# Expert weights split by ScalarE and VectorE between the rows of a tile instead of by GpSimd, and raw weights asked for one expert sooner

## The chip, the cores and the metric

One core of one Trainium2 chip runs the whole program in one launch. The metric is the device time in microseconds (us). A time is the median of several executions; a profile is one execution of its own, taken by the hardware profiler.

## The reference, cut to what matters

The program computes two transformer layers over 8 x 512 = 4096 tokens of width 256 in float32. The change touches only the last part, the mixture of experts of the second layer:

```python
gate = softmax(xt @ Wg + bg);  _, idx = top_k(gate, 2)
sel = one_hot(idx, 8).sum(axis=1) > 0
for e in range(8):
    h = relu(xt @ W1[e] + b1[e])        # 256 -> 1024
    y = h @ W2[e] + b2[e]               # 1024 -> 256
    out = out + sel[:, e:e + 1] * y
```

Each token counts for its two chosen experts alone. `W1[e]` and `W2[e]` together are 2 MB.

## The kernel before

Four stages run one after the other: `stage_f`, `stage_a`, `stage_b` and `stage_c`. The first two are the first layer, `stage_b` is the second layer's attention, the gate and the sorting of tokens by expert into the table `rows`; it also splits the weights of expert 0. `stage_c`, where the whole change lies, runs the experts.

**Products.** TensorE (PE) multiplies in the reduced type `float32r`. To keep float32 accuracy each operand is held as a high part (the value rounded to `float32r`) and a low part (value minus high part), and `product` (L99 to L103) makes three matmuls: low x high, high x low, high x high. So the weights of an expert have to be split before PE may use them: a cast makes `w_hi` from `raw`, a subtract makes `w_lo` from `raw` and `w_hi`. An expert's weights are 128 partitions x 4096 columns; they are split in 4 chunks of 1024 columns (`CHUNKS`, `CHUNK`).

**Tiles.** A tile is 256 token rows of one expert. How many tiles an expert has is known only at run time and is read by every engine from the table `trips` (`tiles_of`, L1718, a load from SBUF to a register); here the eight experts have 7, 5, 3, 7, 1, 1, 9 and 3 tiles, 36 in all. For a tile, SP loads the rows into `x_t` (`load`, L1733, which waits until the previous rows have been used), PE transposes them into `pX` (L1756), ScalarE (ACT) makes `xT_hi` (`x_high`), VectorE (DVE) makes `xT_lo` (`x_low`). Then the 1024 hidden columns are done in 8 rows m of 128. For each m, PE runs `up` (6 matmuls), ACT two ReLUs (`h` and `h_hi`), DVE the subtract `h_lo`, and PE `down` (6 matmuls), which stands `LAG` = 3 rows behind `up`. The `up` of m writes one of 4 banks `pU`. PE waits for `h_lo` before each `down`. The transposes of the next tile stand inside a tile, after m = 5, so a tile is 100 matmuls. At the end DVE adds the bias (`y`, L1840), after waiting for `y_free`, and GpSimd (POOL) adds the 256 rows to the output by two indirect DMAs (`send`), waits until they have landed (`settle`) and then gives `y` free (`y_free`).

**Order of each engine.** Every engine has its own instruction list, written out by hand, and runs it in order; waits are on semaphores. Two of them matter here.

POOL splits the weights ahead of use. Expert 1 is split whole at the start of expert 0. While expert e runs, POOL splits expert e + 2: one chunk per tile, cast before `send` and subtract after it, before `settle`; what is left of the 4 chunks after the expert's last tile follows in a loop of its own (L1898), from `rest` to 4. `rest` is the number of tiles, but at most 3, so every expert has at least one such chunk. PE waits for `splits` before each expert.

SP asks for the raw weights. Three raw buffers hold experts e, e + 1 and e + 2 (`RW` = 3). Raw weights of experts 1 and 2 are asked for by ACT after the first `x_high`, with the bias rows `b2_row` (1 MB) between them; DVE waits for `b2_row` before its first `h_lo`. SP asks for expert e + 2 at the start of expert e, from e = 1 on (L1740 to L1744).

Of the kernel before, what the change touches and what calls it, by code (L numbers as in the profile page):

```python
# [43 lines left out]
NE = 8  # L44
# [15 lines left out]
class Stage:  # L60
# [17 lines left out]
    def sem(self, name):  # L78
        s = self.lasting(name)
        self.cleared.append(s)  # L80
        return s
# [1585 lines left out]
def stage_c(nc, weights, b1, b2, rows, out, dispatch):  # L1667

    with ExitStack() as ctx:
        st = Stage(nc, ctx, "c")
        sb, sem = st.sb, st.lasting
# [23 lines left out]
        b2_in = sem("b2_in")  # L1698
        raw_in = [sem(f"raw_in{i}") for i in range(RW)]
        w_step = sem("w_step")  # L1700
        splits = sem("splits")
        x_in = sem("x_in")
        x_free = sem("x_free")
# [13 lines left out]
        def tiles_of(eng, e):  # L1717
            return eng.value_load(trips[0:1, e:e + 1], min_val=1, max_val=MAX_TRIPS)  # L1718
# [4 lines left out]
        def load_weights(eng, e):  # L1723
            eng.dma_start(raw[e % RW][:], weights[e * P:(e + 1) * P, :]).then_inc(raw_in[e % RW], 16)

        def seen(eng, s, n):
            eng.wait_ge(s, n)
            eng.sem_clear(s)

        with nc.Block() as block:  # L1730
            @block.sync
            def _(sp):
                def load(at):  # L1733
                    seen(sp, x_free, 1)
                    sp.dma_start(x_t[:], rows[bass.ds(at, TILE), :].rearrange("(t p) d -> p t d", p=P)).then_inc(x_in, 16)

                sp.dma_start(b1_c[:], b1).then_inc(b1_in, 16)
                sp.sem_inc(x_free, 1)
                for e in range(NE):
                    if e >= 1 and e + 2 < NE:  # L1740

                        if e >= 2:
                            sp.wait_ge(splits, e - 1)
                        load_weights(sp, e + 2)  # L1744
                    with sp.Fori(0, tiles_of(sp, e)) as i:
                        load(row_of(e, i))
                load(0)

            @block.tensor
            def _(pe):  # L1750
                def transposes():

                    seen(pe, x_in, 16)
                    for c in range(KC):
                        for t in range(TB):
                            last = nc.tensor.transpose(pX[c][:, t * P:(t + 1) * P], x_t[:, t, c * P:(c + 1) * P], ident[:])  # L1756
                        last.then_inc(xT_done, 1)

                def up(w, m):
                    for c in range(KC):  # L1760
                        last = product(nc, pU[m % RH][:], w_hi[w][:, c * FF + m * P:c * FF + (m + 1) * P],
                                       w_lo[w][:, c * FF + m * P:c * FF + (m + 1) * P], xT_hi[:, c, :],
                                       xT_lo[:, c, :], c == 0, c == KC - 1)
                    last.then_inc(up_done[m % RH], 1)

                def down(w, m):
                    seen(pe, h_lo_done[m % RH], 1)
                    cols = slice(KC * FF + m * D, KC * FF + (m + 1) * D)
                    for t in range(TB):
                        ts = slice(t * P, (t + 1) * P)  # L1770
                        last = product(nc, pY[t][:], h_hi[:, m % RH, ts], h_lo[:, m % RH, ts], w_hi[w][:, cols],
                                       w_lo[w][:, cols], m == 0, m == MC - 1)
                        if m == MC - 1:
                            last.then_inc(down_done, 1)

                transposes()
                for e in range(NE):
                    w = e % RW
                    if e:
                        pe.wait_ge(splits, e)  # L1780
                    with pe.Fori(0, tiles_of(pe, e)):
                        seen(pe, xT_lo_done, KC)
                        for m in range(MC):
                            up(w, m)
                            if m >= LAG:
                                down(w, m - LAG)
                            if m == MC - 3:
                                transposes()
                        for m in range(MC - LAG, MC):
                            down(w, m)  # L1790

            @block.scalar
            def _(act):
                def x_high():
                    for c in range(KC):
                        act.wait_ge(xT_done, c + 1)
                        nc.scalar.copy(xT_hi[:, c, :], pX[c][:]).then_inc(xT_hi_done, 1)
                    act.sem_clear(xT_done)
                    act.sem_inc(x_free, 1)

                x_high()
                load_weights(nc.scalar, 1)
                act.dma_start(b2_row[:], b2).then_inc(b2_in, 16)
                load_weights(nc.scalar, 2)
                act.wait_ge(b1_in, 16)
                for e in range(NE):
                    with act.Fori(0, tiles_of(act, e)):
                        for m in range(MC):
                            seen(act, up_done[m % RH], 1)
                            for dst in (h, h_hi):  # L1810
                                nc.scalar.activation(dst[:, m % RH, :], pU[m % RH][:], ACT.Relu,  # L1811
                                                     bias=b1_c[:, e, m:m + 1]).then_inc(relu_done[m % RH], 1)
                        x_high()

            @block.vector
            def _(dve):
                def x_low():
                    for c in range(KC):
                        dve.wait_ge(xT_hi_done, c + 1)
                        if c == KC - 1:  # L1820
                            dve.sem_clear(xT_hi_done)
                        nc.vector.tensor_tensor(xT_lo[:, c, :], pX[c][:], xT_hi[:, c, :],
                                                ALU.subtract).then_inc(xT_lo_done, 1)

                x_low()
                dve.sem_inc(y_free, 1)
                dve.wait_ge(b2_in, 16)
                for e in range(NE):
                    with dve.Fori(0, tiles_of(dve, e)):
                        for m in range(MC):  # L1830
                            seen(dve, relu_done[m % RH], 2)
                            nc.vector.tensor_tensor(h_lo[:, m % RH, :], h[:, m % RH, :], h_hi[:, m % RH, :],  # L1832
                                                    ALU.subtract).then_inc(h_lo_done[m % RH], 1)
                        x_low()
                        seen(dve, y_free, 1)
                        for t in range(TB):
                            dve.wait_ge(down_done, t + 1)
                            if t == TB - 1:
                                dve.sem_clear(down_done)
                            nc.vector.tensor_tensor(y[:, t, :], pY[t][:], b2_row[:, e, :], ALU.add).then_inc(y_done, 1)  # L1840

            @block.gpsimd
            def _(pool):
# [27 lines left out]
                def settle():  # L1871
# [4 lines left out]
                        pool.sem_clear(s)  # L1876
                    pool.sem_inc(y_free, 1)

                for e in range(NE):
                    ahead = e + 2 < NE  # L1880
                    if e == 0:
                        pool.wait_ge(raw_in[1], 16)
                        for c in range(CHUNKS):
                            split_high(1, c * CHUNK)
                            split_low(1, c * CHUNK)
                        pool.sem_inc(splits, 1)
                    if ahead:
                        pool.wait_ge(raw_in[(e + 2) % RW], 16 * (1 + (e + 2) // RW - ((e + 2) % RW == 0)))
                    with pool.Fori(0, tiles_of(pool, e)) as i:
                        load_ids(row_of(e, i))  # L1890
                        if ahead:
                            split_high(e + 2, (i % CHUNKS) * CHUNK)
                        send()
                        if ahead:
                            split_low(e + 2, (i % CHUNKS) * CHUNK)
                        settle()
                    if ahead:
                        with pool.Fori(pool.value_load(rest[0:1, e:e + 1], min_val=1, max_val=CHUNKS - 1), CHUNKS) as i:  # L1898
                            split_high(e + 2, i * CHUNK)
                            split_low(e + 2, i * CHUNK)  # L1900
                        pool.sem_inc(splits, 1)


def rope_tables():
# [121 lines left out]
```

## Time and profile before

| what | us |
| --- | --- |
| median of 3 runs | 2240.65 (2240.03 to 2241.81) |
| profiled execution | 2242.25 |
| its span, first to last instruction | 2240.6 |
| `stage_c` on PE, first to last matmul of the tiles | 1746.76 to 2232.6 |

Over the span PE is busy 1922.1 us (86%), DVE 1301.0 (58%), ACT 895.0 (40%) and POOL 1328.1 (59%), and the mean granted clock of TensorE is 0.940. Times inside the span are counted from its first instruction. "Idle" is the time in which an engine ran nothing just before an instruction, and the name behind an arrow is what ended that wait; "issue" means that nothing which the profile shows was waited for. Instructions that only handle registers, branches, semaphores or the issue of a DMA are not counted as busy. Matmul ends are modelled, and spans on POOL are rough.

### The profile page before, as it was taken

Reading aid. Unit: us, or ns where it says so; the run is one execution under the profiler, and the core shown is the slowest. Engines: PE = TensorE matmul, PEld = TensorE weight load, DVE = VectorE, ACT = ScalarE, POOL = GpSimd, SP = SyncE. Lnnn points to the kernel's source line nnn. Section 1 sums busy time; section 2 is a strip of 40 time slices with the busy share of each in tenths; the row PEclk is TensorE's granted clock in tenths of the full one; section 3 lists DMA queues with packets and bytes.
Section 4 is the critical chain, followed back from the end, with each engine's and each line's share of the span. In section 5 each row is a group of like instructions: output and inputs, shape, how many; then the busy total and the mean of one; then the engine's idle time right before and its main releaser. Section 6 shows DMA issues by size and latency. Waiting matters only on the chain. (4 is left out here: it accounts for less than half of the span.)

```text
span 2240.6 us, 35323 instructions
## 1 busy us (share of the span) xinstructions
PE 1922.1 (86%) x12804; PEld 1333.1 (59%) x12804; DVE 1301.0 (58%) x1857; ACT 895.0 (40%) x1536; POOL 1328.1 (59%) x860
## 2 busy tenths in 40 slices
PE   5777649999999999999999964888885699998798
PEld 4666524454454545454454533666764699998798
DVE  6666436666656565666656523676663466565343
ACT  4554324433434343433434212333321355554454
POOL 2333228886868687887878632544544566666533
PEclk9888869999999999999999977999997899999899
DMA  3212231323222231323232213122213433323122
GB/s 102 75 56 75 86 106 40 76 48 95 57 67 69 50 93 34 95 48 95 57 85 58 57 29 126 32 70 77 61 57 105 133 81 81 77 51 107 29 45 42
DMA packets 81606, 158.63 MB, mean 71 GB/s; under 512 B 14496, under 2 KB 63520, under 8 KB 75552
## 3 DMA queue, kind: packets, MB, share of 16 engines
q1 hardware_dynamic: 66464, 133.40, 21.2%
q0 software_dynamic: 14592, 18.40, 5.0%
q10 hardware_dynamic: 432, 5.24, 0.6%
q8 instruction: 76, 1.25, 0.2%
q14 instruction: 42, 0.34, 0.1%
HBM read 80.84 MB, written 44.17 MB: 56 GB/s over the span
## 5 line engine op out<-in xcount | busy, mean ns | idle before, releaser
L916 ACT ACTIVATE a_pr<-a_pT 128x1024 f32<-128x1024 f32 x256 | 262.1, 1024 | 432.4 <-PE a_pT L739 432.4
L949 POOL TENSOR_TENSOR a_total<-a_total,a_pr 128x1024 f32<-128x1024 f32 x128 | 321.0, 2507 | 149.9 <-ACT a_pr L916 149.5
L821 DVE TENSOR_REDUCE a_row_max<-a_pG 128x2 f32<-128x1024 f32 x256 | 309.2, 1220 | 148.7 <-PE a_pG L713 148.6
L1832 DVE TENSOR_TENSOR c_h_lo<-c_h,c_h_hi 128x256 fp32r<-128x256 f32 x288 | 213.0, 757 | 195.0 <-ACT c_h_hi L1811 176.9
L752 PE MATMUL a_pA<-a_pr,a_v 128*64 128x512 f32 x1024 | 277.0, 619 | 0.1
L1811 ACT ACTIVATE c_h<-c_pU,c_b_c 128x256 f32<-128x256 f32 x288 | 138.8, 482 | 235.1 <-PE c_pU L103 234.5
L949 POOL TENSOR_TENSOR a_total<-a_pr 128x1024 f32<-128x1024 f32 x64 | 151.7, 2370 | 59.7 <-ACT a_pr L916 59.5
L930 POOL TENSOR_TENSOR a_by_cos<-a_by_cos,a_swapped 128x1024 f32<-128x1024 f32 x64 | 155.1, 2424 | 46.3 <-DMA a_swapped<-a_by_sin 46.2
L815 DVE TENSOR_TENSOR a_by_sin<-a_pG,a_sin 128x1024 f32<-128x1024 f32 x64 | 78.4, 1225 | 141.9 <-PE a_pG L103 136.9
L937 POOL TENSOR_TENSOR a_qk_lo<-a_by_cos,a_qk_hi 128x1024 fp32r<-128x1024 f32 x64 | 158.9, 2483 | 2.3 <-ACT a_qk_hi L886 2.3
L1868 POOL DMA_INDIRECT out_x<-c_y,c_ids x72 | 114.7, 1593 | 41.4 <-DVE c_y L1840 22.7
L1811 ACT ACTIVATE c_h_hi<-c_pU,c_b_c 128x256 fp32r<-128x256 f32 x288 | 138.0, 479 | 0.0
L713 PEld LDWEIGHTS a_pG<-a_qk_hi 64*128 64x128 f32 x512 | 46.1, 187 | 150.4 <-issue 89.6
L770 PE MATMUL a_pG<-a_wo,a_att 128*128 128x256 f32 x512 | 119.9, 389 | 15.0 <-DVE a_att L842 15.0
L713 PE MATMUL a_pG<-a_qk_hi 64*128 64x512 f32 x512 | 121.3, 491 | 10.9 <-ACTq L897 6.4
L101 PE MATMUL c_pY<-d_w_hi,c_h_lo 128*128 128x256 f32 x368 | 107.0, 291 | 19.5 <-DVE c_h_lo L1832 18.8
L101 PE MATMUL c_pU<-c_xT_hi,d_w_lo 128*128 128x256 f32 x368 | 109.4, 297 | 12.2 <-remote 11.0
L886 ACT CAST a_qk_hi<-a_by_cos 128x1024 fp32r<-128x1024 f32 x64 | 67.1, 1048 | 126.7 <-POOL a_by_cos L930 126.7
L770 PEld LDWEIGHTS a_pG<-a_wo,a_att 128*128 128x128 f32 x512 | 96.1, 192 | 34.9 <-issue 19.3
L734 PE MATMUL a_pT<-a_qk_hi,a_qk_lo 64*128 64x512 f32 x512 | 113.1, 436 | 1.3 <-ACT a_pr L916 1.0
L273 POOL TENSOR_TENSOR f_base<-f_x_t,f_xn 128x1024 f32<-128x1024 f32 x8 | 18.9, 2363 | 151.2 <-SPq L96 151.2
L739 PE MATMUL a_pT<-a_neg_max,a_ones 64*128 64x512 f32 x512 | 108.3, 417 | 0.0
(248 smaller groups left out, 5072.7 us busy)
## 6 DMA issues: line engine op xcount, KB each, us to landing
a_swapped<-a_by_sin SPq DMA_DIRECT2D x256, 128.0 KB, 2.3
a_inv_by_head<-mid_inverses SPq DMA_DIRECT2D x32, 512.0 KB, 6.0
c_x_t<-mid_rows SPq DMA_DIRECT2D x37, 272.0 KB, 2.8
mid_latents<-f_c_parts SPq DMA_DIRECT2D x8, 1024.0 KB, 3.9
a_latent_parts<-mid_latents SPq DMA_DIRECT2D x8, 1024.0 KB, 7.2
d_raw<-in_weights SPq DMA_DIRECT2D x3, 2048.0 KB, 8.4
c_raw<-in_weights SPq DMA_DIRECT2D x3, 2048.0 KB, 8.1
f_x_t<-in_x SPq DMA_DIRECT2D x8, 512.0 KB, 3.9
```

The lines of the kernel that those rows point to most:

```text
L101: nc.tensor.matmul(out, l_lo, r_hi, start=start, stop=False, **kw)
L713: last = nc.tensor.matmul(pair[:, h, :], qk_hi[rows, u % RQ, 0, t * P:(t + 1) * P], qk_hi[rows, u % RQ, 1, :], start=True, stop=True)
L752: last = nc.tensor.matmul(pA[64 * h:64 * h + 64, :], v[:, t, p, h, :], pr[:, n % RP, h, :], start=(t == 0), stop=(t == NT - 1))
L770: last = nc.tensor.matmul(pair[:, 0, 0:D], att[:, (NP * b + p) % RA, ts], wo[:, p * D:(p + 1) * D], start=(p == 0), stop=(p == NP - 1))
L821: nc.vector.reduce_max(row_max[:, u % 2, :, t], pair[:], AX.X).then_inc(read, 1)
L916: nc.scalar.activation(pr[:, n % RP, :, :], pT[:], ACT.Exp, scale=SCALE).then_inc(exp_done, 1)
L930: nc.gpsimd.tensor_tensor(by_cos[:, u % 2, :, :], by_cos[:, u % 2, :, :], swapped[:], ALU.add).then_inc(rope_done, 1)
L937: nc.gpsimd.tensor_tensor(qk_lo[:, u % RQ, :, :], by_cos[:, u % 2, :, :], qk_hi[:, u % RQ, :, :], ALU.subtract).then_inc(qk_lo_done, 1)
L949: nc.gpsimd.tensor_tensor(total[:, u % 2, :, :], before, pr[:, n % RP, :, :], ALU.add).then_inc(summed, 1)
L1811: nc.scalar.activation(dst[:, m % RH, :], pU[m % RH][:], ACT.Relu, bias=b1_c[:, e, m:m + 1]).then_inc(relu_done[m % RH], 1)
L1832: nc.vector.tensor_tensor(h_lo[:, m % RH, :], h[:, m % RH, :], h_hi[:, m % RH, :], ALU.subtract).then_inc(h_lo_done[m % RH], 1)
L1868: pool.indirect_dma_start(out=out, out_offset=bass.IndirectOffsetOnAxis(ap=ids[:, t:t + 1], axis=0), in_=y[:, t, :], in_offset=None, compu ...
```

## The change

The splitting of experts 3 to 7 leaves POOL. While expert e (1 to 5) runs, ACT casts and DVE subtracts for expert e + 2 in halves of a chunk, 512 columns each: ACT casts after its ReLUs of m = 1 and m = 4, DVE subtracts after its `h_lo` of m = 2 and m = 5. The chunks left after an expert's last tile are done in a loop on ACT and DVE, half by half: ACT casts a half, DVE subtracts it, DVE waits for its own subtract and gives `cast_seen`, and only then ACT goes on. POOL keeps experts 1 and 2, during expert 0. SP asks for the raw weights of e + 3 at the start of expert e, e = 0 included, ahead of that expert's rows.

```diff
+        def wait_split(eng, e):
+            if e in (1, 2):
+                eng.wait_ge(pool_splits, e)
+            elif e > 2:
+                eng.wait_ge(splits, e - 2)
+        def wait_raw(eng, e):
+            eng.wait_ge(raw_in[e % RW], 16 * (e // RW + (e % RW > 0)))
+        def left_of(eng, e):
+            return eng.Fori(eng.value_load(rest[0:1, e:e + 1], min_val=1, max_val=CHUNKS - 1), CHUNKS)
+        def by_engines(e):
+            return e >= 1 and e + 2 < NE
+        def piece(e, i, half):
+            return e % RW, bass.ds((i % CHUNKS) * CHUNK + half * CHUNK // 2, CHUNK // 2)
...
 @block.sync
                 for e in range(NE):
-                    if e >= 1 and e + 2 < NE:
-                        if e >= 2:
-                            sp.wait_ge(splits, e - 1)
-                        load_weights(sp, e + 2)
+                    if e + 3 < NE:
+                        wait_split(sp, e)
+                        load_weights(sp, e + 3)
                     with sp.Fori(0, tiles_of(sp, e)) as i:
                         load(row_of(e, i))
 @block.tensor
-                    if e:
-                        pe.wait_ge(splits, e)
+                    wait_split(pe, e)
 @block.scalar
+                def cast(e, i, half):
+                    w, at = piece(e, i, half)
+                    nc.scalar.copy(w_hi[w][:, at], raw[w][:, at]).then_inc(cast_done[half], 1)
...
+                    if by_engines(e):
+                        wait_raw(act, e + 2)
                     with act.Fori(0, tiles_of(act, e)) as i:
                         for m in range(MC):
...
+                            if by_engines(e) and m in (1, 4):
+                                cast(e + 2, i, m // 4)
                         x_high()
+                    if by_engines(e):
+                        with left_of(act, e) as i:
+                            for half in range(2):
+                                cast(e + 2, i, half)
+                                seen(act, cast_seen, 1)
 @block.vector
+                def split_low(e, i, half):
+                    w, at = piece(e, i, half)
+                    seen(dve, cast_done[half], 1)
+                    nc.vector.tensor_tensor(w_lo[w][:, at], raw[w][:, at], w_hi[w][:, at], ALU.subtract).then_inc(low_done, 1)
...
+                            if by_engines(e) and m in (2, 5):
+                                split_low(e + 2, i, m // 5)
                         x_low()
+                        if by_engines(e):
+                            seen(dve, low_done, 2)
...
+                    if by_engines(e):
+                        with left_of(dve, e) as i:
+                            for half in range(2):
+                                split_low(e + 2, i, half)
+                                seen(dve, low_done, 1)
+                                dve.sem_inc(cast_seen, 1)
+                        dve.sem_inc(splits, 1)
 @block.gpsimd
...
                     with pool.Fori(0, tiles_of(pool, e)) as i:
                         load_ids(row_of(e, i))
-                        if ahead:
-                            split_high(e + 2, (i % CHUNKS) * CHUNK)
+                        if e == 0:
+                            split_high(2, (i % CHUNKS) * CHUNK)
                         send()
-                        if ahead:
-                            split_low(e + 2, (i % CHUNKS) * CHUNK)
+                        if e == 0:
+                            split_low(2, (i % CHUNKS) * CHUNK)
                         settle()
```

## Rows read from the trace of the kernel before

**Rows 1.** Windows: stretch, length, PE, PEld, DVE, ACT, POOL busy, PEclk, DMA, GB/s.
```profile
1746.76:1846.08 99.32, 89.89 (x700) 87.97 (x701) 60.76 (x83) 48.89 (x126) 61.46 (x46) 0.92 0.41 112
1846.08:1860.30 14.22, 12.46 (x102) 12.06 (x102) 9.17 (x13) 6.93 (x18) 9.49 (x7) 1.00 0.25 40
1860.30:2040.64 180.34, 171.95 (x1403) 168.13 (x1401) 113.55 (x169) 97.17 (x252) 115.70 (x90) 0.99 0.37 89
2040.64:2126.09 85.45, 65.53 (x500) 64.25 (x501) 38.63 (x61) 34.98 (x90) 54.66 (x39) 0.88 0.20 32
2126.09:2232.60 106.51, 106.51 (x902) 106.38 (x900) 44.51 (x109) 62.39 (x162) 37.15 (x36) 1.00 0.28 44
```

**Rows 2.** Tile c_h_lo on DVE: count, duration ns min/median/max; whole run, then 2126:2232.
```profile
L1832 DVE TENSOR_TENSOR c_h_lo<-c_h,c_h_hi x288: 409/426/3910, 1758.7 to 2231.1; 128x256 fp32r<-128x256 f32 x144
...
L1832 DVE TENSOR_TENSOR c_h_lo<-c_h,c_h_hi x72: 424/426/492, 2128.1 to 2231.1; 128x256 fp32r<-128x256 f32 x72
```

**Rows 3.** Timeline of POOL, 2065 to 2079: start, length, instruction, [idle before it].
```profile
2065.18 1.24 POOL L1847 CAST d_w_hi<-d_raw  x1 [1.39 <-issue]
...
2069.53 1.04 POOL L1847 CAST d_w_hi<-d_raw  x1 [0.51 <-POOL d_w_lo L1852]
2070.80 2.34 POOL L1852 TENSOR_TENSOR d_w_lo<-d_raw,d_w_hi  x1 [0.24 <-POOL d_w_hi L1847]
...
2078.91 0.79 POOL L1857 DMA_DIRECT2D c_ids_f<-mid_rows  x1 [1.67 <-issue]
```

**Rows 4.** Timeline of PE at three long stalls: the matmul that ends each.
```profile
1975.82 0.38 PE L101 MATMUL c_pY<-d_w_hi,c_h_lo 128*128 128x256 f32 x1 [2.22 <-DVE c_h_lo L1832]
...
2078.38 0.58 PE L101 MATMUL c_pU<-c_xT_hi,d_w_lo 128*128 128x256 f32 x1 [11.03 <-remote]
...
2114.45 0.57 PE L101 MATMUL c_pY<-d_w_hi,c_h_lo 128*128 128x256 f32 x1 [6.80 <-DVE c_h_lo L1832]
```

**Rows 5.** Windows over two stretches of half clock.
```profile
1976.89:1980.30 3.41, 3.41 (x19) 3.41 (x18) 0.88 (x3) 0.84 (x2) 2.03 (x3) 0.50 0.02 0
2110.01:2120.25 10.24, 5.80 (x27) 5.81 (x28) 2.52 (x7) 1.04 (x3) 3.86 (x5) 0.50 0.21 25
```

**Rows 6.** Chain of work at the start of stage_c: start, length, what.
```profile
1741.61 2.82 DMA c_x_t<-mid_rows
...
1746.29 11.28 DMA c_b_row<-in_e_b
```

**Rows 7.** SP's timeline at 1819, then DMA issues (last number: us from issue to landing).
```profile
1819.29 0.38 SPq L1735 DMA_DIRECT2D c_x_t<-mid_rows  x1
1819.88 0.35 SPq L1724 DMA_DIRECT2D d_raw<-in_weights  x1
...
d_raw<-in_weights SPq DMA_DIRECT2D x1, 2048.0 KB, 8.2
...
b_x_t<-mid_x SPq DMA_DIRECT2D x3, 512.0 KB, 10.5
```

**Rows 8.** Lines: one cast and one subtract of 128x512, count, busy us, mean ns.
```profile
L1556 ACT CAST b_wq_hi<-b_raw_q 128x512 fp32r<-128x512 f32 x1 | 0.6, 619 | 3.8 <-DMA b_thresholds<-in_thresholds 3.8
...
L1458 DVE TENSOR_TENSOR b_wq_lo<-b_raw_q,b_wq_hi 128x512 fp32r<-128x512 f32 x1 | 0.7, 693 | 2.6 <-ACT b_wq_hi L1556 2.6
```

**Rows 9.** Timelines of DVE, ACT and PE about 2197.11, where expert 7 begins.
```profile
2194.00 0.42 DVE L1832 TENSOR_TENSOR c_h_lo<-c_h,c_h_hi 128x256 fp32r<-128x256 f32 x1 [1.44 <-ACT c_h_hi L1811]
...
2196.86 0.88 DVE L1840 TENSOR_TENSOR c_y<-c_pY,c_b_row 128x256 f32<-128x256 f32 x2 [0.34 <-PE c_pY L103]
2199.19 0.43 DVE L1832 TENSOR_TENSOR c_h_lo<-c_h,c_h_hi 128x256 fp32r<-128x256 f32 x1 [1.45 <-ACT c_h_hi L1811]
...
2198.21 0.48 ACT L1811 ACTIVATE c_h<-c_pU,c_b_c 128x256 f32<-128x256 f32 x1 [2.38 <-PE c_pU L103]
2198.59 0.47 ACT L1811 ACTIVATE c_h_hi<-c_pU,c_b_c 128x256 fp32r<-128x256 f32 x1
...
2197.11 0.39 PE L101 MATMUL c_pU<-c_xT_hi,c_w_lo 128*128 128x256 f32 x1
```

More of the change, by code:

```diff
@@ L1700, in stage_c @@
         w_step = sem("w_step")
+        cast_done = [sem(f"cast_done{i}") for i in range(2)]
+        cast_seen = sem("cast_seen")
+        low_done = sem("low_done")
+        pool_splits = sem("pool_splits")
         splits = sem("splits")
@@ L1806, in _ @@
                 for e in range(NE):
-                    with act.Fori(0, tiles_of(act, e)):
+                    if by_engines(e):
+                        wait_raw(act, e + 2)
+                    with act.Fori(0, tiles_of(act, e)) as i:
                         for m in range(MC):
@@ L1828, in _ @@
                 for e in range(NE):
-                    with dve.Fori(0, tiles_of(dve, e)):
+                    with dve.Fori(0, tiles_of(dve, e)) as i:
                         for m in range(MC):
@@ L1877, in settle @@
                     pool.sem_inc(y_free, 1)
-                for e in range(NE):
[L1880 to L1886, printed above, removed]
-                    if ahead:
-                        pool.wait_ge(raw_in[(e + 2) % RW], 16 * (1 + (e + 2) // RW - ((e + 2) % RW == 0)))
+                pool.wait_ge(raw_in[1], 16)
+                for k in range(CHUNKS):
+                    split_high(1, k * CHUNK)
+                    split_low(1, k * CHUNK)
+                pool.sem_inc(pool_splits, 1)
+                pool.wait_ge(raw_in[2], 16)
+                for e in range(NE):
                     with pool.Fori(0, tiles_of(pool, e)) as i:
                         load_ids(row_of(e, i))
-                        if ahead:
-                            split_high(e + 2, (i % CHUNKS) * CHUNK)
+                        if e == 0:
+                            split_high(2, (i % CHUNKS) * CHUNK)
                         send()
-                        if ahead:
-                            split_low(e + 2, (i % CHUNKS) * CHUNK)
+                        if e == 0:
+                            split_low(2, (i % CHUNKS) * CHUNK)
                         settle()
[L1897 to L1901, printed above, removed]
+                    if e == 0:
+                        with left_of(pool, 0) as i:
+                            split_high(2, i * CHUNK)
+                            split_low(2, i * CHUNK)
+                        pool.sem_inc(pool_splits, 1)
 def rope_tables():
```

## The prediction

> **What bounds the kernel now.** I read the busy times of the page first: over the span no engine is full, so the share says little. The table by windows for the last stage comes next, cut where PE begins a tile [rows 1]. Its last stretch is the yardstick: nothing is split there, PE is busy for the whole 106.51 us, and 9 tiles take 11.83 us each. What the other stretches take beyond 11.83 per tile is what can be won. Expert 0, 7 tiles: 99.32 - 82.81 = 16.5. First tile of expert 1: 14.22 - 11.83 = 2.4. The other 14 tiles of experts 1 to 3: 180.34 - 165.62 = 14.7. The 5 tiles of experts 4, 5 and the first 3 of expert 6: 85.45 - 59.15 = 26.3. The last three make 43.4, all that the change can act on from expert 1 on.
>
> Where it goes is told by the tile `h_lo` and by PE's stalls. The 256-column subtract takes 0.43 at the median but up to 3.91, and at most 0.49 once POOL splits no more [rows 2]: DVE is held up while POOL subtracts. PE then waits for `h_lo`, 2.22 us in the case shown. Experts 4 and 5 have one tile each, so POOL has three whole chunks left after each; PE waits 11.03 us for them, and 6.80 more for an `h_lo` behind them [rows 4]. A stall has an aftermath: after that of 2.22 the granted clock is 0.50 (1.2 of 2.4 GHz) for 3.41 us, all of them busy (1.7 lost), after that of 6.80 for 10.24, with 5.80 busy (2.9 lost) [rows 5].
>
> **What the change removes.** From the second tile of expert 1 on POOL subtracts nothing, so `h_lo` should stay at the 0.42 to 0.49 of the last stretch [rows 2] and the 43.4 falls to what the new work costs. Expert 0 keeps its 16.5: POOL's work there is the same. So does the first tile of expert 1 (2.4), in which POOL still finishes expert 2.
>
> The Trainium skill, GPSIMD Engine Reference, section Specifications, says that GpSimd's SBUF interfaces are shared with VectorE and contended by VectorE instructions with two SBUF inputs. The long `h_lo` agree; by that rule the new subtracts are as exposed as `h_lo`. The late rows, in which POOL still issues its indirect DMAs, show no more than 0.49, so it changes only the chance of the third rival.
>
> **Pieces inside a tile.** A tile gains two casts and two subtracts of 128x512. This shape is in the trace: 0.62 on ACT, 0.69 on DVE [rows 8], so 1.24 and 1.39 us per tile on engines busy 6.9 and 4.9 of 11.83 (62.39 and 44.51 over 9 tiles) [rows 1]. The second subtract falls into a gap of 1.44 before `h_lo` of m = 6 [rows 9]; the first is queued after `h_lo` of m = 2 and delays that of m = 3 by well under 1 us, which PE needs only after two more `up`, two `down` and the transposes. I cost both at nothing. If the cover were gone it would be 0.69 for each of the 17 tiles of experts 1 to 5.
>
> **Chunks left after the last tile.** This is the new wait. Experts 1, 2, 3 leave 1 chunk each and 4, 5 leave 3: 9 chunks, five ends. In the loop ACT may not go on until DVE has subtracted, and queued behind ACT's wait are all ReLUs of the next expert. One chunk: two casts and two subtracts, 2 x (0.62 + 0.69) = 2.62. Hand-overs: ACT to DVE 0.13 (ReLU ends 2199.06, `h_lo` starts 2199.19 [rows 9]), twice. DVE to ACT, with a wait for its own end, is not in the trace; nearest are POOL's idle times between cast and subtract, 0.24, and across a loop's branch, 0.51 [rows 3]; I take one of each. Sum 3.63; bounds 2.62 (hand-overs free) and POOL's own chunk, 0.24 + 2.34 + 0.51 + 1.04 = 4.13.
>
> An end with one chunk, t = 0 where PE would start the next tile (2197.11 in [rows 9]): DVE ends its bias adds at +0.63. Entering the loop costs POOL 1.39, settling its stores included [rows 3]; I take 0.8, so the first subtract starts at +1.4. Then 0.69 + 0.24 + 0.62 + 0.13 + 0.69 = 2.4: +3.8. Leaving the loop takes POOL 1.67 up to its next DMA [rows 3]; I take 1.2 up to ACT's first ReLU: +5.0, against +1.1 without a loop (2198.21). From that ReLU to the end of its `h_lo` is 1.41, and I take 0.1 more to PE: +6.5. PE would be there after 24 of its 100 matmuls, 0.24 x 11.83 + 0.1 = +2.95. Stall 3.55, 0.1 for reading the next count, and 1.7 for the clock (nearest case the 2.22 stall): 5.35. Bounds: 3.65 with the clock kept, 6.55 with the 2.9. With three chunks: 3.55 + 0.1 + 2 x 3.63 = 10.9, and 2.5 for the clock (between 1.7 and 2.9): 13.4.
>
> From expert 1 on the new excess is 2.4 + 3 x 5.35 + 2 x 13.4 = 45.3 in place of 43.4: +1.9. The two short experts get little better, since ACT and DVE taking turns need 3.63 a chunk where POOL needs 4.13, and three ends that POOL hid partly now stop PE.
>
> **Raw weights sooner.** For experts 4 to 7 the load has tiles to spare: SP waits for the split of expert e, done an expert earlier, and asks before the rows of expert e, whose own wait for a free `x_t` is a tile long (about 11.83), longer than the 8.2 [rows 7]. But for expert 0 SP now asks for the 2 MB of expert 3 ahead of the very first rows, on the same queue. Before, these rows land 2.82 after they are asked for (1741.61 to 1744.43), and the whole start hangs on them: ACT asks for raw weights 1 and the bias rows only after `x_high`, and the bias rows, 11.28 us, hold DVE's first `h_lo` [rows 6]. The pair rows and raw weights in the other order: 1819.29 to 1819.88 + 8.2 = 1828.08, or 8.8 for both [rows 7]. If the queue keeps its order, the second of the pair lands 8.8 after the first is asked for, wherever the rows stand: SP's request goes out ahead of reading the tile count, about 1 us before the 1741.61; I take 1740.65, and 1740.65 + 8.8 = 1749.45, which is 5.0 later. Bounds: 0.4 (the issue alone, 0.35) and 7.7 (the 512 KB `b_x_t` that stood behind a 2 MB load landed after 10.5 [rows 7], less 2.8). Everything behind moves as one, since raw 1, the bias rows and raw 2 are asked for after it.
>
> The Trainium skill, DMA: Bandwidth & Descriptors, section Queues, rings and completion order, says that on each DMA engine descriptors are consumed in ring order, though a later one may finish its write first; different queues are served in turn. The `b_x_t` that landed late agrees with the first half. By the second half alone the rows would slip through, which is the first rival.
>
> **Sum.** +5.0 + 1.9 = +6.9 us. The profiled execution took 2242.25, so its like would take 2249.2; it lies 1.6 above the median of the runs shown, 2240.65, to which the forecast refers: 2247.6, slower by 0.31%.
>
> **Rivals.**
> 1. The rows are not held behind the weights: the start moves by 0.4. For it: other transfers overlap in this trace. Against: the 10.5 of `b_x_t`. Then +2.3: 2243.0, no change that can be told; not slower, where I forecast slower.
> 2. Hand-overs cost next to nothing: a chunk takes 2.62. For it: both engines' queues run ahead and the first cast is done early. Against: POOL's 0.24 and 0.51 for the same steps. 9 x 1.01 = 9.1 less: -2.2, 2238.5, no change. It decides from 2.87 a chunk down, where the sum passes zero; with the start of rival 1 it would be -6.8, 2233.9, faster.
> 3. The pieces lengthen the tile, because DVE's subtracts are held up or ACT comes late to `x_high`: 17 x 0.69 = 11.7 more, 2259.3. For it: the 3.91 of [rows 2] is such a hold-up. Against: the gaps of [rows 9] and the 0.49.
>
> **How the numbers follow.** About 0.2% (4.5 us) is what a measurement of this kernel can tell from no change. Chances: forecast 0.54, rival 1 0.14, rival 2 0.15 (0.07 of it together with rival 1), rival 3 0.11, others 0.06. Faster has the 0.07 and 0.02 of the others: 0.09. No change has 0.14 + 0.08, 0.06 of the forecast's low side (the clock kept at the three short ends is -5.1) and 0.01: 0.29. Slower has the rest: 0.62. The forecast's own range is 2243 to 2254: low with the clock kept, high with 4.13 a chunk (+4.5) and 1.2 more clock at one end. The range reaches from 2236 (rival 2 and half of the start) to 2256 (high side and 2.5 of the start's upper bound).
>
> **What would show it.** The first `c_x_t` landing near 1749.4, more than 7 us after its issue and not 2.82, and the first `h_lo` near 1763.7. Tiles of experts 1 to 3, apart from each first one, at 11.83. The pieces at 0.62 and 0.69. PE waiting for `h_lo` some 3.5 us at the first `down` of experts 2, 3 and 4, and near 11 at that of 5 and 6, with the clock at 0.50 behind them. The forecast is wrong if the first rows land at their old time, if the tiles do not come down to 11.83, or if the ends stop PE for less than 2.5 us.

## The result

The changed kernel takes 2252.67 us (median of 5 executions, 2250.23 to 2257.68), the kernel before 2241.81 beside it: ratio 1.005, 95% interval 1.0038 to 1.0062. Run once more with the later experiments it took 2250.35 against 2240.70, ratio 1.0044 (1.0027 to 1.0061). So it is slower by 0.4 to 0.5%, 10 to 11 us; the forecast was 2247.6, slower by 7.

The profiled execution took 2250.23, with a span of 2248.6. Compared with the profile before, the spans differ by only 8.0, less than the medians do. The reason is that the stages ahead of `stage_c`, which have the same code, do not take the same time in every execution: SP's first DMA of `stage_c` goes out at 1736.84 us in one of the profiles below and at 1742.34 in another. The length of `stage_c` alone, from that DMA to the end of the span, is the better measure. This row of SP's timeline is from the kernel before:

```profile
1740.18 0.37 SPq L1737 DMA_DIRECT2D c_b_c<-in_e_b  x1
```

That gives 2240.6 - 1740.18 = 500.4 us before. Now the changed kernel, same view. The columns are start, length and instruction; the third row sums two loads.

```profile
1738.35 0.37 SPq L1762 DMA_DIRECT2D c_b_c<-in_e_b  x1
1738.84 0.36 SPq L1730 DMA_DIRECT2D d_raw<-in_weights  x1
1740.16 9.36 SPq L1760 DMA_DIRECT2D c_x_t<-mid_rows  x2
```

2248.6 - 1738.35 = 510.25: 9.85 us more, which agrees with the medians. It is found in two places.

**The start.** The chain of waits of the changed kernel (start, length, what):

```profile
1740.16 7.46 DMA c_x_t<-mid_rows
...
1749.45 11.04 DMA c_b_row<-in_e_b
```

The first rows land 7.46 us after they are asked for, not 2.82 [rows 6], and the bias rows, which DVE's first `h_lo` waits for, are asked for 5.0 us later in the stage (11.10 after SP's first DMA, before 6.11). PE's first tile begins at 1749.95 [the first row of the next table], 11.60 after SP's first DMA; before, 1746.76 - 1740.18 = 6.58. The start costs 5.02.

**From expert 1 on.** The table by windows of the changed kernel, cut at the same tiles as [rows 1], with the same columns (stretch, length, PE, PEld, DVE, ACT, POOL busy, granted clock, DMA share, GB/s):

```profile
1749.95:1849.09 99.14, 88.28 (x700) 86.37 (x701) 60.86 (x83) 48.68 (x126) 61.42 (x46) 0.93 0.40 113
1849.09:1863.84 14.75, 12.47 (x102) 12.07 (x101) 11.23 (x15) 7.96 (x20) 10.01 (x7) 1.00 0.23 38
1863.84:2041.62 177.78, 170.40 (x1402) 169.60 (x1401) 87.45 (x201) 114.20 (x285) 58.56 (x57) 0.97 0.36 78
2041.62:2134.09 92.47, 65.96 (x502) 65.11 (x502) 36.56 (x79) 44.53 (x107) 20.69 (x20) 0.85 0.19 30
2134.09:2240.60 106.51, 106.51 (x902) 106.38 (x900) 44.23 (x109) 62.35 (x162) 37.26 (x36) 1.00 0.28 44
```

The last stretch is 106.51 as before, so the yardstick of 11.83 per tile holds, and expert 0 is the same (99.14, before 99.32). Beyond 11.83 a tile, the three stretches between lose 2.9, 12.2 and 33.3: 48.4 in all, where the kernel before lost 43.4 (2.4, 14.7 and 26.3). The sum: +5.0 for the start, -0.2 for expert 0, +5.0 from expert 1 on.

The row for `h_lo` on DVE from the second tile of expert 1 to the end (count, ns min/median/max), first of the kernel before, then of the changed one, shows that what the change is for did come about: the longest subtract falls from 3877 ns to 474.

```profile
L1832 DVE TENSOR_TENSOR c_h_lo<-c_h,c_h_hi x224: 409/426/3877, 1862.3 to 2231.1; 128x256 fp32r<-128x256 f32 x112
```

```profile
L1873 DVE TENSOR_TENSOR c_h_lo<-c_h,c_h_hi x224: 418/426/474, 1865.8 to 2239.1; 128x256 fp32r<-128x256 f32 x112
```

What took its place are five waits of PE, each at the first `down` of an expert, in PE's timeline (the last bracket is the idle time before the matmul):

```profile
1918.23 0.58 PE L101 MATMUL c_pY<-c_w_hi,c_h_lo 128*128 128x256 f32 x1 [3.88 <-DVE c_h_lo L1873]
...
1960.01 0.38 PE L101 MATMUL c_pY<-d_w_hi,c_h_lo 128*128 128x256 f32 x1 [3.50 <-DVE c_h_lo L1873]
...
2048.54 0.39 PE L101 MATMUL c_pY<-c_w_hi,c_h_lo 128*128 128x256 f32 x1 [3.81 <-DVE c_h_lo L1873]
...
2073.72 0.58 PE L101 MATMUL c_pY<-c_w_hi,c_h_lo 128*128 128x256 f32 x1 [11.39 <-DVE c_h_lo L1873]
...
2098.87 0.58 PE L101 MATMUL c_pY<-d_w_hi,c_h_lo 128*128 128x256 f32 x1 [11.31 <-DVE c_h_lo L1873]
```

They add up to 33.9. Around each the granted clock goes to half for a while; the five stretches and their sum:

```profile
1916.75:1923.58 6.83, 5.35 (x25) 5.36 (x26) 2.58 (x6) 4.45 (x12) 0.78 (x1) 0.50 0.16 18
1961.13:1964.54 3.41, 3.41 (x18) 3.41 (x17) 1.79 (x4) 2.22 (x6) 0.78 (x1) 0.50 0.03 0
2049.87:2053.28 3.41, 3.41 (x18) 3.41 (x18) 1.79 (x4) 2.20 (x6) 0.78 (x1) 0.50 0.05 5
2066.94:2077.18 10.24, 3.46 (x16) 3.46 (x17) 3.79 (x8) 5.19 (x13) 0.78 (x1) 0.50 0.01 0
2090.83:2104.48 13.65, 5.61 (x26) 5.62 (x27) 4.21 (x8) 5.70 (x14) 0.78 (x1) 0.50 0.01 1
sum 37.54, PE 21.24 PEld 21.26 DVE 14.15 ACT 19.77 POOL 3.88; mean PE 4.25 PEld 4.25 DVE 2.83 ACT 3.95 POOL 0.78
```

PE works for 21.24 us at 1.2 GHz in place of 2.4, so about half of that, 10.6, is lost to the clock. Waits and clock make 44.5 of the 45.3 that the five first tiles take beyond 11.83 each. All other tiles of experts 1 to 6 stand at 11.81 to 11.92, but for the first of expert 1.

How a wait of 11.4 arises can be read in the timelines of DVE and ACT at the end of expert 4 (PE begins the next tile at 2059.23). DVE:

```profile
2060.63 0.69 DVE L1864 TENSOR_TENSOR d_w_lo<-d_raw,d_w_hi  x1 [0.77 <-remote]
2062.48 0.71 DVE L1864 TENSOR_TENSOR d_w_lo<-d_raw,d_w_hi  x1 [1.16 <-ACT d_w_hi L1826]
2064.59 0.69 DVE L1864 TENSOR_TENSOR d_w_lo<-d_raw,d_w_hi  x1 [1.40 <-ACT d_w_hi L1826]
...
2070.38 0.69 DVE L1864 TENSOR_TENSOR d_w_lo<-d_raw,d_w_hi  x1 [1.16 <-ACT d_w_hi L1826]
2073.14 0.43 DVE L1873 TENSOR_TENSOR c_h_lo<-c_h,c_h_hi 128x256 fp32r<-128x256 f32 x1 [2.07 <-ACT c_h_hi L1840]
```

ACT:

```profile
2061.61 0.62 ACT L1826 CAST d_w_hi<-d_raw  x1 [3.13 <-DVEq L1734]
2063.73 0.62 ACT L1826 CAST d_w_hi<-d_raw  x1 [1.50 <-DVEq L1734]
...
2072.17 0.47 ACT L1840 ACTIVATE c_h<-c_pU,c_b_c 128x256 f32<-128x256 f32 x1 [2.04 <-remote]
```

The first half's cast was made ahead of these rows; from there on the two engines never work at the same time. A chunk, from one first subtract to the next, takes 2064.59 - 2060.63 = 3.96. Of that 2.6 is work. From the end of a subtract to the cast it takes 0.29, from the end of the cast to the next subtract 0.25; across the loop's branch 0.54 and 0.24. The next expert's first ReLU then follows 1.1 us after the last subtract.

### The profile page after: what moved, and what is told of

It reads as the page before. It is cut to its first block and busy times, and to the rows that moved or that the text cites. A ratio compares the mean times of both kernels' runs of the same rounds, so it can differ in the third digit from the quotient of the medians.

```text
span 2248.6 us, 35561 instructions
## 1 busy us (share of the span) xinstructions
PE 1917.8 (85%) x12804; PEld 1333.0 (59%) x12804; DVE 1269.4 (56%) x1909; ACT 922.5 (41%) x1588; POOL 1238.2 (55%) x808
## 5 line engine op out<-in xcount | busy, mean ns | idle before, releaser
L1873 DVE TENSOR_TENSOR c_h_lo<-c_h,c_h_hi 128x256 fp32r<-128x256 f32 x288 | 154.8, 544 | 217.1 <-ACT c_h_hi L1840 198.1
L930 POOL TENSOR_TENSOR a_by_cos<-a_by_cos,a_swapped 128x1024 f32<-128x1024 f32 x64 | 157.2, 2457 | 45.3 <-DMA a_swapped<-a_by_sin 45.1
L102 PE MATMUL c_pU<-c_xT_lo,d_w_hi 128*128 128x256 f32 x368 | 105.6, 287 | 0.0
```

The lines of the kernel that those rows point to most:

```text
L102: nc.tensor.matmul(out, l_hi, r_lo, start=False, stop=False, **kw)
L930: nc.gpsimd.tensor_tensor(by_cos[:, u % 2, :, :], by_cos[:, u % 2, :, :], swapped[:], ALU.add).then_inc(rope_done, 1)
```

## The experiments

All were timed beside the kernel before. Ratios are to it, with 95% intervals; "stage_c" is the length defined above, for the profiled execution (500.4 before, 510.25 with the change).

### The start, from both sides

```diff
# e1_raw3_later, against the changed kernel (SP)
-                    if e + 3 < NE:
+                    if e == 1:
+                        load_weights(sp, 3)
+                    if 1 <= e and e + 3 < NE:
                         wait_split(sp, e)
                         load_weights(sp, e + 3)
# e2_raw3_sooner_alone, against the kernel before (SP)
-                    if e >= 1 and e + 2 < NE:
-                        if e >= 2:
-                            sp.wait_ge(splits, e - 1)
+                    if e == 0:
+                        load_weights(sp, 3)
+                    if e >= 2 and e + 2 < NE:
+                        sp.wait_ge(splits, e - 1)
                         load_weights(sp, e + 2)
```

Expected of e1: 

> The changed kernel, but the raw weights of expert 3 are asked for behind expert 0's rows (at e = 1, where the kernel before asked for them) and no longer ahead of the first rows. Theory: the 2 MB ahead of the rows on SP's queue cost the start about 5 us (stage c's first tile starts 11.60 us after SP's first DMA of the stage with the change, 6.58 us before it), and the rest of the change about 5 us, so this kernel takes 3 to 5.5 us less than the changed one, near 2248 us, and its first tile starts again some 6.6 us into the stage. Rival: the start is given back behind (weights 1 and 2 are then cast and subtracted nearer to the first rows, and expert 0's tiles end no sooner): within 1 us of the changed kernel.

Expected of e2: 

> The kernel before, with one part of the change alone: the raw weights of expert 3 asked for ahead of the first rows. The split stays as it was. Theory: plus 4 to 5.5 us on the kernel before, near 2246.5 us, all of it ahead of the first matmul tile. Rival: the split of the kernel before, which POOL does in lump, gains from raw weights that lie ready and gives it back: within 1 us of the kernel before.

Measured: e1 2245.46 us, ratio 1.0018 (1.0008 to 1.0028), `stage_c` 504.8; e2 2245.57, ratio 1.0018 (1.0008 to 1.0028), `stage_c` 504.95. SP's first DMA and PE's first tile, e1:

```profile
1736.93 0.37 SPq L1762 DMA_DIRECT2D c_b_c<-in_e_b  x1
...
1743.66 0.58 PE L101 MATMUL c_pU<-c_xT_hi,d_w_lo 128*128 128x256 f32 x1 [1.13 <-DVE c_xT_lo L1859]
```

and e2:

```profile
1737.45 0.37 SPq L1737 DMA_DIRECT2D c_b_c<-in_e_b  x1
...
1749.04 0.58 PE L101 MATMUL c_pU<-c_xT_hi,d_w_lo 128*128 128x256 f32 x1 [1.13 <-DVE c_xT_lo L1822]
```

The first tile begins 6.73 into the stage without the early request and 11.59 with it, on either split. The rows land 2.98 after their request in e1 and 7.44 in e2. The effect is alone in e2 (+4.5 of `stage_c`) and taken away in e1 (-5.5), and the two parts of the change add up: 4.5 + (504.8 - 500.4) = 8.9 of the 9.85. The rival, that the start is given back behind, falls: at most half a us comes back.

### No loop at the ends

```diff
# e3_no_loop, against the changed kernel (ACT; the same for DVE's loop)
-                    if by_engines(e):
-                        with left_of(act, e) as i:
-                            for half in range(2):
-                                cast(e + 2, i, half)
-                                seen(act, cast_seen, 1)
```

Expected: 

> The changed kernel without the loop of leftover chunks at an expert's end, on both engines; this leaves out the chunks that the loop would have split (one each for experts 2, 3 and 4, three each for 5 and 6), so those experts run partly on old split weights. The pieces between the rows of a tile stay. Theory: the five ends hold all of the loss behind expert 1 (6.6, 5.4, 5.8, 13.4 and 14.2 us over a tile's 11.83 us in the changed kernel's profile), so without them 43 to 46 us less than the changed kernel, near 2208 us, with every tile from expert 1 on at about 11.85 us. Rival: a good part of the wait at the ends is not the loop but the next expert's first casts, register loads or a transfer that comes late: 20 us less or fewer, and a stall of PE stays at each of the ends.

Measured: 2206.73 us, ratio 0.984 (0.9821 to 0.9858), 46 below the changed kernel; `stage_c` 466.0. The windows of e3 that answer to the third and fourth of the changed kernel:

```profile
1864.81:2030.83 166.02, 166.02 (x1403) 165.61 (x1401) 84.86 (x197) 111.19 (x280) 58.41 (x57) 1.00 0.38 84
2030.83:2090.54 59.71, 59.68 (x501) 59.37 (x501) 26.72 (x65) 36.64 (x94) 20.68 (x20) 1.00 0.29 46
```

e3 leaves the chunks of the loop unsplit, so it shows what the loop costs and is no way to do without it. 14 tiles at 11.86 and 5 at 11.94: the loop held all of it, 44.5 us, and the casts and subtracts inside the tiles, which stayed, cost PE nothing. The clock is 1.00 in both.

### The loop in whole chunks

```diff
# e4_whole_chunks, against the changed kernel (DVE; ACT casts 1024 columns at once in the same way)
-                            for half in range(2):
-                                split_low(e + 2, i, half)
-                                seen(dve, low_done, 1)
-                                dve.sem_inc(cast_seen, 1)
+                            w, at = (e + 2) % RW, bass.ds((i % CHUNKS) * CHUNK, CHUNK)
+                            seen(dve, cast_done[0], 1)
+                            nc.vector.tensor_tensor(w_lo[w][:, at], raw[w][:, at], w_hi[w][:, at],
+                                                    ALU.subtract).then_inc(low_done, 1)
+                            seen(dve, low_done, 1)
+                            dve.sem_inc(cast_seen, 1)
```

Expected: 

> The changed kernel with the leftover loop in whole chunks of 1024 columns, one cast and one subtract each, in place of two halves; the columns are the same, the hand-overs between ScalarE and VectorE half as many. Theory: a chunk of two halves takes 3.76 us in the changed kernel's profile, of which 2 x (0.62 + 0.69) = 2.62 is work and the rest, 1.14, is hand-over; with one hand-over fewer a chunk saves some 0.6 to 0.9 us, nine chunks 5 to 8 us, near 2246 us. Rival: the ends wait for the work itself, or the two halves overlap enough that nothing is saved: within 2 us of the changed kernel.

Measured: 2237.86 us (2232.41 to 2242.11), ratio 0.9981 (0.9969 to 0.9992); `stage_c` 495.2, 15 less than with the change. Both theories were too small. DVE at the end of expert 4:

```profile
2050.89 1.23 DVE L1890 TENSOR_TENSOR d_w_lo<-d_raw,d_w_hi  x1 [1.14 <-remote]
2053.94 1.23 DVE L1890 TENSOR_TENSOR d_w_lo<-d_raw,d_w_hi  x1 [1.83 <-ACT d_w_hi L1848]
2056.99 1.23 DVE L1890 TENSOR_TENSOR d_w_lo<-d_raw,d_w_hi  x1 [1.82 <-ACT d_w_hi L1848]
```

A chunk now takes 3.05. That is 0.91 less than the 3.96 read above, at the upper end of the 0.6 to 0.9 expected (the 3.76 in the expectation was too low). But the first chunk of each end saves more: its cast is made while ACT would wait anyway, and a whole chunk's cast is hidden there, not half of one, so 1.23 stands on the path where there were 0.69 + 1.16 + 0.71 = 2.56. PE's five waits come to 23.2 in place of 33.9 (2.15, 2.16, 2.13, 8.54, 8.19). That is 10.7 of the 15.1 by which the five first tiles get shorter; the other 4.4 is the clock (PE's busy time in these tiles falls by as much, 70.6 to 66.2). It shows in the windows of the first tiles of experts 2, 3 and 4:

```profile
1909.77:1925.62 15.85, 13.70 (x102) 13.51 (x101) 7.17 (x16) 7.96 (x20) 4.13 (x4) 0.89 0.23 40
1949.35:1963.68 14.33, 12.17 (x101) 11.98 (x101) 7.16 (x16) 7.83 (x20) 4.12 (x4) 1.00 0.24 39
2034.71:2049.22 14.51, 12.35 (x102) 11.95 (x101) 7.35 (x16) 8.79 (x21) 4.13 (x4) 1.00 0.24 39
```

Three waits of 2.13 to 2.16: behind one the clock falls, behind two it does not, and the tile is 1.3 to 1.5 us longer for it.

### PE kept at work

```diff
# e5_busy_pe, against the changed kernel (PE, ahead of an expert's tile loop)
                     wait_split(pe, e)
+                    for k in range(24 if e in (2, 3, 4) else 84 if e in (5, 6) else 0):
+                        nc.tensor.matmul(pU[0][:], w_hi[w][:, 0:P], w_hi[w][:, 0:TILE], start=True, stop=True)
```

Expected: 

> The changed kernel with dummy matmuls on PE (results thrown away) ahead of the first tile of experts 2, 3, 4 (24 each) and 5, 6 (84 each), so that PE works through most of the time in which it would stand still at the ends; the dummies fill 2.8 and 9.9 us of waits of about 4.1 and 11.6 us. Nothing is taken off the chunks. Theory: behind each wait of the changed kernel the clock stands at half for 3.4 to 13.7 us, and the ends cost 2.45, 1.6, 1.7, 1.7 and 2.6 us beyond the wait itself, 10 in all; with PE kept at work this part goes: 7 to 10 us less than the changed kernel run beside it, with 1.00 as the granted clock of the five first tiles. Rival: the clock falls for another reason than PE's standing still, or the dummies come in the way of ScalarE's first ReLU: within 2 us of the changed kernel, or slower.

Measured: 2243.02 us, ratio 1.0007 (0.9993 to 1.0021), 7.3 below the changed kernel beside it; `stage_c` 499.8, 10.5 less. The windows of the five first tiles, dummies included (first and last, and the sum):

```profile
1914.18:1930.32 16.14, 14.96 (x127) 14.76 (x125) 7.38 (x17) 8.56 (x21) 4.13 (x4) 1.00 0.23 38
...
2080.48:2104.10 23.62, 22.18 (x187) 21.98 (x185) 9.12 (x19) 10.02 (x23) 4.13 (x4) 1.00 0.14 20
sum 95.36, PE 89.24 PEld 88.25 DVE 41.58 ACT 47.44 POOL 20.74; mean PE 17.85 PEld 17.65 DVE 8.32 ACT 9.49 POOL 4.15
```

They took 104.4 in the changed kernel. The 9.1 between is the clock's part of the ends, with every chunk's work untouched. The granted clock is 1.00 in all five; PE still waits 0.87 to 1.50 us in each, the longest here:

```profile
2071.41 0.38 PE L101 MATMUL c_pY<-c_w_hi,c_h_lo 128*128 128x256 f32 x1 [1.50 <-DVE c_h_lo L1875]
```

The 36.2 that remain beyond 59.15 are the loop itself.

### The changed kernel again

Expected: 

> The changed kernel once more, unaltered, beside the others on one chip: what its time is against the kernel before (2252.7 to 2241.8 when first run) and how far one execution lies from another. Theory: the loss is the start (5.0 us) and the ends (2.0 us in the traces, with what the clock costs behind five waits varying by some 1 to 3 us from run to run), so plus 7 to 11 us. Rival: a part of the first measurement was chance: plus 3 to 5 us.

Measured: 2250.35 us (2248.26 to 2257.05), 9.65 above the kernel before; `stage_c` 509.8. The traces of the two executions agree within 0.1 us at every one of the five ends.

### All of the split inside the tiles

If the loop is the loss and the pieces are free, every piece should go into the tile. In e6 each tile of experts 1 to 5 splits all eight halves, in every tile anew, so nothing is left at the end; `piece` takes fixed columns, each half has its own semaphore, and raw weights 3 are asked for as in e1.

```diff
# e6_all_in_tile, against the changed kernel
+        CASTS = (1, 3, 4, 5, 6)
+        LOWS = {2: (0,), 4: (1,), 5: (2, 3), 6: (4,)}
# ACT, behind the ReLUs of m; then behind x_high
-                            if by_engines(e) and m in (1, 4):
-                                cast(e + 2, i, m // 4)
+                            if by_engines(e) and m in CASTS:
+                                cast(e + 2, CASTS.index(m))
                         x_high()
+                        if by_engines(e):
+                            for k in range(len(CASTS), 2 * CHUNKS):
+                                cast(e + 2, k)
# DVE, behind h_lo of m; then behind x_low; then behind the bias adds
+                            if by_engines(e):
+                                for k in LOWS.get(m, ()):
+                                    split_low(e + 2, k)
                         x_low()
                         if by_engines(e):
-                            seen(dve, low_done, 2)
+                            split_low(e + 2, 5)
...
+                        if by_engines(e):
+                            for k in (6, 7):
+                                split_low(e + 2, k)
+                            seen(dve, low_done, 2 * CHUNKS)
# the loops of leftover chunks are taken out on ACT and DVE, as in e3
```

Expected: 

> A version without any leftover loop: each tile of experts 1 to 5 splits all eight pieces of 512 columns of the weights two experts on, between its own rows (five casts by ScalarE behind the ReLUs of m = 1, 3, 4, 5, 6 and three behind x_high; subtracts behind h_lo of m = 2, 4, 5, 5, 6, behind x_low, and two behind the bias adds), again in every tile of that expert, so that nothing is left at its end; and raw weights 3 asked for behind expert 0's rows. ScalarE is then busy some 6.9 + 8 x 0.62 = 11.9 of a tile's 11.83 us at most, VectorE 4.9 + 8 x 0.69 = 10.4. Theory: with no hand-over at the ends these fall to a tile's time and the start's 5.0 us are won back: some 2203 us, up to 2215 with 0.7 us more for each of the 17 tiles. Rival: ScalarE is the bound within the tile and each of the 17 tiles gets 1 to 2 us longer, which gives back 17 to 34 us: 2220 to 2240 us.

Measured: 2217.25 us (2214.06 to 2221.65), ratio 0.9889 (0.9869 to 0.9909), just beyond the theory's upper end; `stage_c` 474.7. The loops' waits are gone, but tiles of experts 1 to 3 that are not the first of their expert take 12.19 us or more (up to 12.39, and 13.05 the second of expert 1). ACT is not the cause: in such a tile its first ReLU waits for PE. DVE is. Here are ACT's first ReLU and then DVE's timeline where a tile begins at 1991.54:

```profile
1992.54 0.48 ACT L1843 ACTIVATE c_h<-c_pU,c_b_c 128x256 f32<-128x256 f32 x1 [0.61 <-PE c_pU L103]
```

```profile
1992.29 1.28 DVE L1865 TENSOR_TENSOR c_w_lo<-c_raw,c_w_hi 128x512 fp32r<-128x512 f32 x2
1994.08 0.76 DVE L1874 TENSOR_TENSOR c_h_lo<-c_h,c_h_hi 128x256 fp32r<-128x256 f32 x2 [0.51 <-ACT c_h_hi L1843]
```

ReLU of m = 0 had ended at 1993.38. The two subtracts behind the bias adds, and 0.51 for settling them and for the loop's branch, hold the tile's first `h_lo`; PE's matmuls follow one another every 0.12, and here there is a step of 0.39 (1994.27 to 1994.66). So e7 moves one subtract away from there:

```diff
# e7_all_in_tile_spread, against e6
-        CASTS = (1, 3, 4, 5, 6)
-        LOWS = {2: (0,), 4: (1,), 5: (2, 3), 6: (4,)}
+        CASTS = (0, 1, 3, 4, 5, 6)
+        LOWS = {1: (0,), 2: (1,), 4: (2,), 5: (3, 4), 6: (5,)}
# k = 6 behind x_low, only k = 7 behind the bias adds
```

Expected: 

> The version that splits all eight pieces within each tile, with one piece shifted: in it the two subtracts behind the bias adds held the next tile's first h_lo, so that PE waited 0.39 us at its first down product and a tile took 12.19 us in place of 11.82. Here ScalarE casts once more between the rows (behind m = 0, two in place of three behind x_high), VectorE subtracts behind h_lo of m = 1 too, and only one subtract stands behind the bias adds. Theory: the first h_lo of a tile comes some 0.6 us sooner, tiles of experts 1 to 4 fall to 11.85 to 11.95 us and first tiles of an expert by 0.5, in all 5 to 7 us less: near 2211 us. Rival: the cast behind m = 0 delays the ReLUs of m = 1 and 2 by 0.5 us, which h_lo waits for, and PE waits as long at the second down product: tiles stay at 12.1 to 12.3 us and the time within 2 us of 2217.

Measured: 2205.28 us (2201.67 to 2209.11), ratio 0.9826 (0.98 to 0.9851), the best of all, 36 us below the kernel before; `stage_c` 465.2, 9.5 below e6, where the theory had 5 to 7. Windows of e7, second to fourth stretch:

```profile
1848.35:1865.40 17.05, 12.83 (x102) 12.06 (x101) 14.74 (x19) 10.83 (x26) 10.94 (x8) 1.00 0.22 32
1865.40:2031.95 166.55, 166.54 (x1402) 165.72 (x1401) 132.36 (x282) 149.94 (x364) 58.69 (x56) 1.00 0.38 84
2031.95:2092.66 60.71, 60.41 (x502) 59.56 (x502) 34.38 (x79) 42.44 (x106) 20.89 (x20) 1.00 0.29 46
```

14 tiles now take 166.55, 11.90 each, with ACT busy for 149.94 of it: 6.8 of the 9.5 between `stage_c` of e6 and e7 come from here (173.38 in e6), 1.8 from the five tiles behind, the rest from expert 0 and the first tile of expert 1. That tile is the one that stays long, 17.05, because POOL is still splitting expert 2 in it. DVE, POOL and PE in that tile:

```profile
1852.82 3.90 DVE L1874 TENSOR_TENSOR c_h_lo<-c_h,c_h_hi 128x256 fp32r<-128x256 f32 x1 [0.22 <-ACT c_h_hi L1843]
...
1857.92 1.52 DVE L1865 TENSOR_TENSOR d_w_lo<-d_raw,d_w_hi 128x512 fp32r<-128x512 f32 x1
```

```profile
1853.49 2.94 POOL L1904 TENSOR_TENSOR c_w_lo<-c_raw,c_w_hi  x1
1857.84 1.06 POOL L1899 CAST c_w_hi<-c_raw  x1 [1.41 <-issue]
```

```profile
1856.87 0.39 PE L101 MATMUL c_pY<-c_w_hi,c_h_lo 128*128 128x256 f32 x1 [2.68 <-DVE c_h_lo L1874]
```

DVE's first row is long beside a subtract of POOL, its second beside a cast; PE's waits for `h_lo` in this tile add up to 4.2 of the 5.2 that it takes beyond 11.83.

The Trainium skill, GPSIMD Engine Reference, section Specifications, says that GpSimd's SBUF interfaces are shared with VectorE and contended by VectorE instructions with two SBUF inputs; both rows of DVE agree (3.90 in place of 0.43, 1.52 in place of 0.69).

## Why the prediction was right in sign and mechanism, and low by some 3 us

- **What bounds the kernel.** Right: with POOL's subtracts gone the long `h_lo` are gone, and tiles that are not the first of their expert fall to about 11.82. What could be won there was 43.4; e7, with the start left as it was, takes 35.2 out of `stage_c`. The changed kernel has new losses there, and they hang on the loop (e3).
- **Pieces inside a tile, costed at nothing.** Right: they take 0.63 and 0.69 us (0.62 and 0.69 in [rows 8]), and e3 has 14 tiles at 11.86. Rival 3 falls for two pieces a tile. Its mechanism exists, though: with eight pieces, badly placed, e6 loses 0.37 a tile.
- **The start, +5.0.** Right, to 0.02, and by its mechanism: rows behind 2 MB on one queue. Rival 1 falls by e1 and e2: the weights and the rows are asked for on one queue, SP's, so there is no second queue on which the rows could slip through. The Trainium skill, DMA: Bandwidth & Descriptors, section Queues, rings and completion order, says that on each DMA engine descriptors are consumed in ring order; the 7.46 and 7.44 behind the weights against 2.98 without them agree.
- **Chunks left after the last tile.** The mechanism was right, the size too small: 45.3 was forecast from expert 1 on, 48.4 came. Of the 3.1 between, PE's five waits are 1.6 (33.9 for 32.3), the clock behind them 0.5, the first tile of expert 1 0.5, and 0.5 is spread over the rest. The term that was too small in the waits is the hand-over in a chunk. From ACT to DVE it was taken from ReLU to `h_lo`, 0.13; in the loop it is 0.25. DVE clears a semaphore in both cases; in the loop its sequencer also works out the piece's address, 0.08 us at 2062.36, in the chain of waits. With DVE to ACT at 0.29 for 0.24 and the branch at 0.54 for 0.51, a chunk takes 3.96 where 3.63 was forecast, and two of the five ends have three chunks. The entry (first subtract 1.40 after the tile's end), and 1.1 + 0.97 us from the last subtract to the first `h_lo`, were as forecast.
- **The clock.** Forecast 3 x 1.7 + 2 x 2.5 = 10.1; the half-clock rows give 10.6 and e5 gets 9.1 of it back. Right in the sum, with some luck: half of PE's busy time at half clock is 2.7, 1.7 and 1.7 at the one-chunk ends, 1.7 and 2.8 at the others, and the differences even out.
- **The first tile of expert 1, costed as before at 2.4.** It takes 2.9. The new pieces share DVE with POOL's last chunks there, but that they cost the 0.5 is not shown: in e1, with the same pieces, this tile takes 12.62 and the one before it 13.67.
- **Rival 2, free hand-overs.** Falls: 1.32 of the 3.96 are hand-over, and it needed 2.87 or less a chunk. e4, with half the hand-overs, gets to 3.05. That its 2237.86 lies near the rival's 2238.5 is chance: of its 15 us the shorter chunks behind the first are 3.6, the rest is in the main the first chunk of each end and the clock.
- **The sum.** +6.9 forecast, +9.85 in `stage_c`: 3.1 more from expert 1 on, 0.2 less in expert 0. Set on the median of 2240.65, 9.85 would have been 2250.5.

What stays open: why the clock falls behind one wait of 2.15 and neither behind another of 2.16 nor behind the 2.68 in e7. How far e7's first tile of expert 1 would shrink if POOL's share were also moved was not tried.

## What to carry to other kernels

Work that two engines do by turns costs its hand-overs, and where nothing else runs these are on the path: put such pieces between the rows of a steady loop, where engines run side by side, even if some are then done several times over (e7 does each expert's split once per tile and is the fastest). A big transfer asked for "sooner" on the queue that carries the first small one makes the small one wait its whole length; ask behind it. When the effect looked for is a few us, compare the stage that the change touches, not the span: here that settled what the two spans left open, 8.0 or 9.85.

## What the hardware showed that was not expected

- Two halves of 512 columns cost more than one chunk of 1024 even without hand-overs: casts 2 x 0.62 against 1.04, subtracts 2 x 0.69 against 1.23.
- With waits of 2.13 to 2.16 us on PE the clock fell in one case of three (e4). Behind the 2.22 of the kernel before it fell [rows 5], behind the 2.68 of e7 it was still 1.00 over the whole tile: here the length of a wait did not tell by itself.
- `stage_c` began at 1736.84 to 1742.72 us in the profiles, behind the same code: a spread as large as the effect looked for.
